# Written-out rounds in all four stages, and SBUF-to-SBUF copies in the last one

### What does this kernel compute?

```
h = tok(x)                          # keeps 375 of 750 tokens by score, gated
h = h + L0_attn(layernorm(h))       # 4 heads of 16, relative positions
h = h + L0_ffn(layernorm(h))        # 8 experts, top 2
h = h + L1_attn(layernorm(h))       # 8 heads, 64 slices
h = h + L1_ffn(layernorm(h))        # 4 heads x 4 query experts, causal attention
```

```
sx = x @ hl_w.T + hl_b                                    # 4 heads of 16
q = einsum('bnsd,neod->bneso', sx, wq); k, v = sx @ wk, sx @ wv
scores = einsum('bnesd,bntd->bnest', q, k) * 4 + causal   # 16 query sets of 375 x 375
out = softmax(scores) @ v
mixed = sum over experts of out, weighted by softmax(gate)
hn = layernorm(mixed + resid)                             # resid: heads of batches 0 to 3
hx = layernorm(two small layers(hn) + hn); result = hx * softmax(hx @ fgate_w.T)
```

### Which lines change?

Three things. First, `rounds` no longer makes a loop; every round of every engine in every stage is written out with plain numbers. Second, the DRAM tensor is gone: SyncE copies from `parts` to `Q` and `K` within SBUF, in two groups. The six copies that need only first parts wait for ScalarE's `hi` (and, as before, for the slot's last use); the other six wait for `parts`. ScalarE may now write the next batch's first part only when all twelve copies have landed (`stacked`). The columns of the projection weights are reordered so that both sides of a copy run in the same order. Third, GpSimd's step is reordered: `leave_rest` 2 and `other_parts` 1 move up to before mask 1, `other_parts` 2 moves ahead of the norm's root, and a new wait `yield_port` behind `take_root(.., 0)` holds GpSimd until VectorE has finished the mixed heads' norm (`fx`).

```diff
 def rounds(eng, step, lags, tally, n, period=2, first=0, tail=0):
-    peel = lags + period
-    peel += (n - tail - peel) % period
-    for t in range(first, peel):
-        ...
-        step(t, t % period)
-    ...
-    count = (n - tail - peel) // period
-    if count:
-        with eng.Fori(0, count) as g:
-            tally.base, tally.n = g * per + entry, 0
-            for i in range(period):
-                step(g * period + (peel + i), (peel + i) % period)
-    tally.base, tally.n = entry + count * per, 0
-    for t in range(n - tail, n + lags):
+    for t in range(first, n + lags):
         step(t, t % period)
...
-    heads = z(D, 4, HE, 2, DH2)
+    queries, keys, values = z(D, 2, DH2, HE, 2), z(D, 1, 2, DH2, HE), z(D, 1, HE, 2, DH2)
...
-            heads[rows, e % 2, n, e // 2] = l["wq"][n, e].T
-        heads[rows, 2, n, 0] = l["wk"][n].T
-        heads[rows, 3, n, 0] = l["wv"][n].T
+            queries[rows, e % 2, :, n, e // 2] = l["wq"][n, e].T
+        keys[rows, 0, 0, :, n] = l["wk"][n].T
+        values[rows, 0, n, 0] = l["wv"][n].T
...
             def stack(b, slot):
                 wait(sp, e_ready, (b - 2) * NU)
                 wait(sp, stacked, b * 32 * len(q_parts))
-                sp.wait_ge(parts_done, (b + 1) * NP)
-                sp.dma_start(qk_dram, parts[:]).then_inc(parts_stored, 16)
-                sp.wait_ge(parts_stored, (b + 1) * 16)
-                for g, (qp, kp) in enumerate(zip(q_parts, k_parts)):
-                    rows = slice(g * DH2, (g + 1) * DH2)
-                    sp.dma_start(Q[rows, slot].rearrange("d (a i) s -> d a i s", i=2), rows_of[qp, :, :, 0:2]
-                                 ).then_inc(stacked, 16)
-                    sp.dma_start(K[rows, slot], keys_of[0, kp, 2]).then_inc(stacked, 16)
+                sp.wait_ge(hi_done, (b + 1) * NP)
+                for first in (True, False):
+                    for g, (qp, kp) in enumerate(zip(q_parts, k_parts)):
+                        rows = slice(g * DH2, (g + 1) * DH2)
+                        if (qp == 0) == first:
+                            sp.dma_start(Q[rows, slot].rearrange("d q s -> d (q s)"), parts[:, qp, 0:2, :]).then_inc(stacked, 16)
+                        if (kp == 0) == first:
+                            sp.dma_start(K[rows, slot].rearrange("d h s -> d (h s)"),
+                                         parts[0:DH2 * HE, kp, 2, :]).then_inc(stacked, 16)
+                    if first:
+                        sp.wait_ge(parts_done, (b + 1) * NP)
...
             def first_part(b, slot, i):
                 if i == 0:
-                    wait(act, parts_stored, b * 16)
+                    wait(act, stacked, b * 32 * len(q_parts))
...
+            def yield_port(b):
+                pool.wait_ge(fx_ready, b + 1)
+
             def step(r, par):
...
                 if on[5]:
                     take_root(bs[5], s[5], 0)
+                    yield_port(bs[5])
                 if on[1]:
                     leave_rest(bs[1], s[1], 1)
                     other_parts(bs[1], s[1], 0)
+                    leave_rest(bs[1], s[1], 2)
+                    other_parts(bs[1], s[1], 1)
                 if on[4]:
                     mask_context(bs[4], s[4], 1)
                     mask_context(bs[4], s[4], 2)
...
                     mask_context(bs[4], s[4], 3)
                 if on[1]:
-                    leave_rest(bs[1], s[1], 2)
-                    other_parts(bs[1], s[1], 1)
+                    other_parts(bs[1], s[1], 2)
                 if on[0]:
                     take_norm_root(bs[0], s[0])
-                if on[1]:
-                    other_parts(bs[1], s[1], 2)
-                if on[0]:
                     leave_rest(bs[0], s[0], 0)
```

More of the change, by code:

```diff
@@ L215, in weight_layout @@
         for e in range(EE):
-            heads[rows, e % 2, n, e // 2] = l["wq"][n, e].T
-        heads[rows, 2, n, 0] = l["wk"][n].T
-        heads[rows, 3, n, 0] = l["wv"][n].T
-    k.add("w_heads", heads.reshape(D, 4, 128))
+            queries[rows, e % 2, :, n, e // 2] = l["wq"][n, e].T
+        keys[rows, 0, 0, :, n] = l["wk"][n].T
+        values[rows, 0, n, 0] = l["wv"][n].T
+    k.add("w_heads", np.concatenate([v.reshape(D, -1, 128) for v in (queries, keys, values)], 1))
     gw = z(128, EE, HE * EE)
@@ L266, in rounds @@
 def rounds(eng, step, lags, tally, n, period=2, first=0, tail=0):
-    peel = lags + period
-    peel += (n - tail - peel) % period
-    for t in range(first, peel):
-        if t == peel - period:
-            before = tally.n
-        step(t, t % period)
-    per = tally.n - before
-    entry = tally.base + tally.n
-    count = (n - tail - peel) // period
-    if count:
-        with eng.Fori(0, count) as g:
-            tally.base, tally.n = g * per + entry, 0
-            for i in range(period):
-                step(g * period + (peel + i), (peel + i) % period)
-            assert tally.n == per
-    tally.base, tally.n = entry + count * per, 0
-    for t in range(n - tail, n + lags):
+    for t in range(first, n + lags):
         step(t, t % period)
@@ L2113, in slices, with query_experts @@
         return tensor, scalar, vector, gpsimd
-def query_experts(k, ctx, qk_dram, out):
+def query_experts(k, ctx, out):
     nc, nb, F, B, W, bank = k.nc, k.nb, k.F, k.B, k.W, k.bank
@@ L2178, in query_experts @@
         folded, set_up, p_ready, v_ready, nz_ready, nz_done, v_kept = map(sem, ("folded", "set_up", "p", "v", "nz", "nz_done", "v_kept"))
-        hi_done, full_done, parts_done, parts_stored, stacked = map(sem, ("hi", "full", "parts", "parts_stored", "stacked"))
+        hi_done, full_done, parts_done, stacked = map(sem, ("hi", "full", "parts", "stacked"))
         m_ready, m_read, neg_ready, neg_turned, maxT_kept = map(sem, ("m", "m_read", "neg", "neg_turned", "maxT"))
@@ L2208, in sync @@
         def sync(sp):
-            rows_of = qk_dram.rearrange("(a d) p i s -> p d a i s", d=DH2)
-            keys_of = qk_dram.rearrange("(h a d) p i s -> a p i d h s", a=2, d=DH2)
             def stack(b, slot):
@@ L3080, in one, with tower @@
     return h[:, bass.ds(b, 1), :].rearrange("p o f -> p (o f)")
-def tower(nc, nb, x, fpack, bpack, wpack, packs, s_dram, qk_dram, out):
+def tower(nc, nb, x, fpack, bpack, wpack, packs, s_dram, out):
     with ExitStack() as ctx:
@@ L3093, in tower @@
         with nc.cleanup_on_exit(), ExitStack() as c:
-            query_experts(k, c, qk_dram, out)
+            query_experts(k, c, out)
 def kernel(**inputs):
@@ L3111 @@
     out = nc.dram_tensor("out", (nb, S, D), F32, kind="ExternalOutput").ap()
-    qk_dram = nc.dram_tensor("query_key_parts", (128, 3, 3, S), BF16).ap()
     s_dram = nc.dram_tensor("scores", (nb * CI, TP), F32).ap()
-    tower(nc, nb, *args, (f, b, w), s_dram, qk_dram, out)
+    tower(nc, nb, *args, (f, b, w), s_dram, out)
     r = run_bass_kernel_spmd(nc, [arrays], core_ids=[0])
```

### What does the profiler show before the change?

How to read it: one execution, slowest core, us unless ns; L and a number is a source line. 1 busy time by engine, 2 the same in 40 slices (tenths; PEclk the granted TensorE clock), 3 DMA queues, 4 the chain that set the end, 5 groups by cost and what they waited for, 6 DMA issues and landing times.

```text
span 3388.6 us, 81043 instructions
## 1 busy us (share of the span) xinstructions
PE 3081.6 (91%) x24964; PEld 2193.7 (65%) x24964; DVE 2615.6 (77%) x7699; ACT 1817.5 (54%) x4484; POOL 1301.8 (38%) x1368
## 2 busy tenths in 40 slices
PE   0699999999999899998999998999999999999995
PEld 0588888888888634444777776666666666666663
DVE  4788888888888578886888865788777777778773
ACT  0355555555555445554766643555555555555552
POOL 1443444434344144441000022445445444444432
PEclk9999999999999989997888867999889989989996
DMA  4100000000000000000000013443333333333420
GB/s 140 35 22 22 14 21 14 21 20 15 21 14 8 1 1 0 0 0 1 1 0 0 0 28 58 71 66 64 59 59 59 58 59 60 70 57 63 68 36 4
DMA packets 74280, 110.98 MB, mean 33 GB/s; under 512 B 20105, under 2 KB 65481, under 8 KB 73577
## 3 DMA queue, kind: packets, MB, share of 16 engines
q1 hardware_dynamic: 72936, 106.85, 16.9%
q10 hardware_dynamic: 1024, 0.39, 0.0%
HBM read 76.01 MB, written 30.82 MB: 32 GB/s over the span
## 4 chain that ended last, share of the span: by engine, by line
PE 25%; issue 9%; POOL 6%; DMA 6%; DVE 5%; SPq 2%; ACT 1%; POOLq 0%; DVEq 0%; ACTq 0%
DMA qe_K<-query_key_parts 4%; PE psum L2329 3%; PE psum L1660 3%; PE psum L2315 2%; PE psum L2343 2%; POOL qe_root L3032 2%; PE psum L2302 2%; DMA query_key_parts<-qe_parts 2%; PE psum L2366 2%; PE psum L1689 2%; PE psum L1677 1%; SPq L2221 1%; PE psum L1731 1%; SPq L2223 1%; POOL qe_parts L3014 1%
## 5 line engine op out<-in xcount | busy, mean ns | idle before, releaser
L2782 DVE TENSOR_REDUCE qe_top<-psum 125x1 f32<-125x375 f32 (+2 forms) x896 | 500.8, 596 | 238.1 <-PE psum L2302 235.7
L2589 ACT ACTIVATE qe_E<-psum 125x375 f32<-125x375 f32 (+1 forms) x896 | 459.0, 531 | 285.1 <-PE psum L2302 261.0
L2302 PE MATMUL psum<-bconst 125*125 125x125 bf16 (+2 forms) x1792 | 491.3, 274 | 0.0
L625 PE MATMUL psum<-Q,K 96*125 96x125 f32 (+3 forms) x2304 | 404.5, 311 | 0.5 <-ACT E L836 0.4
L2315 PE MATMUL psum<-qe_K,qe_Q 96*125 96x375 bf16 (+2 forms) x1536 | 332.0, 300 | 59.4 <-DMA qe_K<-query_key_parts 32.3
L625 PEld LDWEIGHTS psum<-Q,K 96*125 96x125 f32 (+1 forms) x2304 | 334.3, 189 | 24.5 <-issue 1.2
L2329 PE MATMUL psum<-qe_Q,qe_K 97*125 97x375 bf16 (+2 forms) x1536 | 336.8, 299 | 2.4 <-ACT qe_E L2589 2.0
L1175 POOL TENSOR_TENSOR Q<-rot 64x375 f32<-64x375 f32 (+1 forms) x256 | 305.7, 1213 | 73.4 <-DVE rot L976 61.4
L836 ACT ACTIVATE E<-psum 125x500 f32<-125x500 f32 x384 | 226.2, 589 | 172.7 <-PE psum L645 169.5
L2315 PEld LDWEIGHTS psum<-qe_K,qe_Q 96*125 96x125 bf16 x1536 | 182.4, 148 | 167.1 <-DVE qe_top L2782 71.6
L2302 PEld LDWEIGHTS psum<-bconst 125*125 125x125 bf16 x1792 | 266.4, 149 | 9.8 <-issue 6.9
(11 more groups left out here) (341 smaller groups left out, 7199.7 us busy)
## 6 DMA issues: line engine op xcount, KB each, us to landing
qe_Q<-query_key_parts SPq DMA_DIRECT2D x192, 187.5 KB, 6.2
query_key_parts<-qe_parts SPq DMA_DIRECT2D x32, 843.8 KB, 3.6
s_row<-scores SPq DMA_DIRECT2D x32, 366.2 KB
qe_K<-query_key_parts SPq DMA_DIRECT2D x192, 46.9 KB, 6.6
x_tokens<-x SPq DMA_DIRECT2D x32, 187.5 KB
x_chunks<-x SPq DMA_DIRECT2D x4, 750.0 KB
E<-x SPq DMA_DIRECT2D x4, 750.0 KB
out<-qe_hout SPq DMA_DIRECT2D x32, 93.8 KB
```

What stands on the lines that cost most here:

```text
L625: nc.tensor.matmul(out[:, first * TP:(first + n) * TP].rearrange("p (o q) -> p o q", o=n), t.K[0:rows(h), par, h, jt * TP:(jt + 1) * TP], ...
L2302: return nc.tensor.matmul(out, B("ident_b")[0:TP, 0:TP], rhs, start=False, stop=True, skip_group_check=True)
L2589: nc.scalar.activation(E[:, e % 2, a:a + width], bank[0:TP, 4 + n % 2, 0:width], ACT.Exp).then_inc(e_done, 1)
L2782: nc.vector.tensor_reduce(dst, src, AX, ALU.max).then_inc(m_read, 1)
```

### How long did it take before?

| | us |
|---|---|
| median of 3 runs | 3391.55 (3384.52 to 3399.0) |
| profiled execution, its own time | 3390.36 |
| its span, first to last instruction | 3388.6 |
| busy: PE / DVE / ACT / POOL | 3081.6 / 2615.6 / 1817.5 / 1301.8 |
| instructions | 81043 |
| mean granted TensorE clock | 0.92 of 2.4 GHz |

### Did it help?

Run time went down by 6.4%.

| | median, us | runs | profiled execution's span, us |
|---|---|---|---|
| before | 3395.3 | 3384.5 to 3429.6 (4) | 3388.6 |
| after | 3183.0 | 3176.5 to 3185.6 (4) | 3181.9 |

The ratio of after to before is 0.936, 95% interval 0.929 to 0.942: the kernel is 6.4% faster. The forecast was 3203 us with a range of 3150 to 3275. In the kernel after, most lines named before stand 19 lower (L2315 is L2296, L2566 is L2547, L2756 is L2737).

What follows compares the result with a forecast made beforehand. TensorE was taken as the bound, losing idle time and then half-clock stretches. Gains of 31 + 0 + 5 + 138 + 15 = 189 us from 3390.4 gave 3201, with the median's 1.2 3203 us; range 3150 to 3275.

Steps and rivals of the forecast that it cites:

- 4 to 7, the 28 rounds: Last stage: 28 rounds of 35.3 us, 988 us in all against 1126.7; gain 138 us.
- outside them: Outside the 28 last-stage rounds: 8.4 us of load waits, each followed by a slow stretch worth some 3 us; gain 15.
- rival (b): More than forecast: `slices` partly leaves its slow stretch, last-stage rounds come to 34.8 us; 3164 us; chance 0.16.
- step 3: `slices`: 25 rounds at 13.4 us instead of 13.6; gain 5 us, at most 43 if the slow stretch goes.
- Steps 1 and 2: Writing the rounds out gains 31 us in the first stage's 22 rounds and 0 in `experts`.
- Step 4: Last stage: the issue gap, 3.2 us once in three rounds, goes with the loop's branch; counted within the rounds' sum.
- Step 5: Last-stage loads: parts ready 14.0 us in, copies landed at 21.5, margin 13 us; the 23.9 us of load waits go.
- a sign of being right: Last stage: ScalarE's L2566 waits for no DMA, the late copies landing about 21 us into the round.
- a sign of being wrong: Last stage: ScalarE's L2566 waits over 1.5 us for the copies.
- Step 6: Last stage: ScalarE's `first_part` waits for copies; 1.5 us slip free, past landing 23.5 one us per us, then slow stretch.
- rival (d): Last stage: copies landing at 28.4 us hold ScalarE, rounds take 45.0 us; 3475 us, slower than before; chance 0.08.
- Step 7: Last stage: GpSimd's yield removes TensorE's 0.74 us `fx` wait; moved work brings 0.7 us new idle time per round.

Runs made afterwards that it cites:

- e1: The kernel after with the rounds of all stages in loops again: 3293.7 us, 0.971 of before.
- e11: The kernel after with `experts` in loops of 6 rounds on all its engines: 3188.1 us, 0.938 of before.
- e2: The kernel before with all rounds written out and nothing else changed: 3301.8 us, 0.970 of before.
- e12: The kernel after with `experts` in loops of 9 rounds on all its engines: 3192.6 us, 0.940 of before.
- e5: The kernel after with the parts stored to DRAM and loaded from there again, as before: 3192.9 us, 0.940 of before.
- e6: The kernel after with GpSimd's operations in their old order, copies and yield kept: 3308.8 us, 0.974 of before.
- e4: The kernel after with all twelve copies issued after the last part, none early: 3357.9 us, 0.989 of before.
- e8: The kernel after with the last stage's rounds in a loop on TensorE alone: 3258.6 us, 0.959 of before.
- e10: The kernel after with the last stage's rounds in a loop on ScalarE, VectorE and GpSimd only: 3230.7 us, 0.951 of before.

### Why was the prediction right, and where its sizes were off?

| term | forecast, us | measured, us |
|---|---|---|
| 1 first stage | 31 | 33.3 |
| 2 `experts` | 0 | 0.4 |
| 3 `slices` | 5 | 9.5 |
| 4 to 7, the 28 rounds | 138 | 151.0 |
| outside them | 15 | 13.7 |
| later start | | -1.2 |
| sum | 189 | 206.7 |

The measured column is the difference of the same marks in the two profiled executions. Of the forecast's error of 18 us, 13 lie in the rounds. The median of 3183 us stands 2 us below the prediction's own band for its forecast (3185 to 3220), midway between its 3203 and the 3164 of rival (b), whose round of 34.8 us is the one measured; (b)'s gain in `slices` can't be told (step 3).

*Steps 1 and 2* hold: 30 us by the 22 rounds (e1 loses 27 of them again), 3.6 more outside them, which no step had; nothing in `experts`. That its turns are free was a matter of a short body (e11).

*Step 3* can't be judged. From the first round of `slices` to the last stage's first scores it took 418.0 us after and 427.5 before, but it lay between 410.8 and 428.5 in the twelve kernels that ran the same `slices` code, the changed one and e2 to e12. The time goes with how much of the stage is at half clock: 119 us of e12's 410.8, 121 of the 418.0 after, 134 of the 427.5 before, 152 of e5's 428.5. What decides it no run shows; that 9.5 came near the 5 is luck. e1, with the loop back, took 429.2.

*Step 4* holds: no issue gap of 3 us is left. The price per turn was a gap and a slow stretch, and it falls due with a margin too (e1).

*Step 5*: parts ready at 14.6 (14.0 forecast), the late copies landed 22.7 to 24.1 in (21.5 forecast), because the six took 8.2 to 9.5 us from there (7.5 forecast). So a sign of being right failed: ScalarE's cast does wait for a DMA, 0.5 us a round, 1.4 at most against the 1.5 given as a sign of being wrong. The 23.9 us of load waits went. But the step gave a margin of 13 us as what was bought, and 0.2 to 2.2 were enough: the order of GpSimd's work did it, and the copies were not needed (e5). The forecast's sum does not suffer by it, as it only needs the waits to be gone.

*Step 6* holds in its mechanism: ScalarE holds TensorE once the copies land late enough. The slip without a price, 1.5 us by estimate, was there up to 1.4 (rounds whose cast came 24.0 and 24.2 in were no longer than the others). The price beyond a landing of 23.5 was too high: one us per us and a slow stretch besides would be 8 us in e6 and 10 in e4, where 4.3 and 6.1 were measured, the stretch included. So too rival (d): it added a whole slow stretch of 5.2 us to TensorE's wait, where e4's is worth 2.1.

*Step 7* is the term that was mis-sized. The old gap went, as said. Of new idle time the step took 0.7 us, for operations that go from 0.36 to 1.0 beside the moved work; they went to 0.46 and 0.50 in the round shown, and all of TensorE's idle time is 0.44 us. It also took TensorE's busy time from the undisturbed round of before, 34.59, where the 28 rounds have 34.41. Together (0.26 + 0.18) x 28 = 12 us.

### What carries over to other kernels?

When TensorE is the bound and runs at full clock, price a stall as the gap and the slow stretch behind it, and take the stretch from a stall of the same kind: 5.2 us behind a turn, 2.1 to 2.5 behind a wait for ScalarE. Remove what makes rounds uneven before buying margin: here 0.2 to 2.2 us of margin did as well as 11. When a buffer's readers finish at two times, give each group its own semaphore; one count for all made ScalarE wait for copies that did not read what it overwrote, and only so did the placing of GpSimd's work begin to matter. Write a loop out where its body is long for the engine; for the short ones it brings nothing: `experts` gained nothing.

### What was not expected of the hardware?

A stalling turn was dearer when one engine made it alone: TensorE's cost 78.6 us against 67.2 when all looped, with a second gap of 2.6 us each time (e8). And ScalarE's stall at a turn was 4.1 us (24.3 in 6) when TensorE did not stall beside it (e10), where it was 2.3 before and 2.7 in e1. What both wait for at that point the runs do not show.
